# Local attention: one of two score matmul groups moved ahead of a wait

### What does this kernel compute?

```python
q = q * cos * scale + rotate_half(q) * sin * scale     # k likewise with 1/scale
sim = jnp.einsum('bhwid,bhwjd->bhwij', bq, bk)         # bq = q * 8
mask = (i < j) | (i > j + WINDOW) | (j == -1)
sim = jnp.where(mask, -jnp.finfo(sim.dtype).max, sim)
attn = jax.nn.softmax(sim, axis=-1)
out = jnp.einsum('bhwij,bhwjd->bhwid', attn, bv)
x = x + o @ wo
```

### What does the change do?

The wait for the second head's exponential of unit n-2 is replaced by one for the first head's at the start, and the old wait now stands behind the first head's first mask and its first 512 columns (for 640 keys), or all its columns (for fewer). The remaining matmuls keep their order.

```diff
--- before.py
+++ after.py
@@ -1101,11 +1101,10 @@
 
 def pe_unit(pe, e, l, n, ti, hp):
 
+
     g = e.g
     k = nkeys(ti)
     t0 = max(ti - 4, 0) * 128
-    if n > 1:
-        pe.wait_ge(*g.on("fp_exp", l, n - 2, 1))
 
     def mask(side, c0, what, start):
         pe.matmul(out=scores_at(e, n, side, k, c0, c0 + 128), lhsT=e.IDENT, rhs=what, start=start,
@@ -1117,20 +1116,26 @@
                          rhs=kF(e, hp, t0 + c0, c1 - c0, *rows), start=False, stop=True,
                          skip_group_check=True)
 
+    if n > 1:
+        pe.wait_ge(*g.on("fp_exp", l, n - 2, 0))
     if k == 640:
         mask(0, 0, e.OLD, True)
+        scores(0, 0, 512)
+        if n > 1:
+            pe.wait_ge(*g.on("fp_exp", l, n - 2, 1))
         mask(0, 512, e.NEW, True)
         mask(1, 0, e.OLD, False)
         mask(1, 512, e.NEW, True)
         scores(0, 512, 640).then_inc(*g.done("sc_a", l, n))
-        scores(0, 0, 512)
         scores(1, 128, 640)
         pe.wait_ge(*g.on("sc_a", l, n))
         scores(1, 0, 128).then_inc(*g.done("sc_mm", l, n))
     else:
         mask(0, k - 128, e.NEW, True)
+        scores(0, 0, k)
+        if n > 1:
+            pe.wait_ge(*g.on("fp_exp", l, n - 2, 1))
         mask(1, k - 128, e.NEW, True)
-        scores(0, 0, k)
         scores(1, 0, k).then_inc(*g.done("sc_mm", l, n))
```

### What does the profiler show before the change?

One profiled execution on the slowest core, in us unless ns is written; L12 is line 12 of the kernel. 1 busy time (PEld: TensorE's weight loads), 2 busy tenths in 40 slices (PEclk: granted clock), 3 DMA queues, 4 the chain that ended last, 5 costly groups with the idle time before them and its releaser, 6 DMA issues.

```text
span 2145.7 us, 32031 instructions; the slowest of 8 cores (2130.1 to 2145.7 us)
## 1 busy us (share of the span) xinstructions
PE 1830.3 (85%) x11184; PEld 820.1 (38%) x11360; DVE 837.6 (39%) x1132; ACT 850.7 (40%) x1373; POOL 559.5 (26%) x669
## 2 busy tenths in 40 slices
PE   5998888886876776999999999967766999999895
PEld 1443333343332343444344444423333444444342
DVE  0213222112674686222432221856761224423436
ACT  0126777886333676123222100446761223223302
POOL 2004443343263165122001100641651221011001
PEclk8999988897897587999999999985988999999998
DMA  9433011332333577495014431245877874244312
GB/s 135 67 71 69 2 21 41 74 79 67 87 102 82 119 136 136 76 151 99 11 21 78 74 59 37 62 93 122 139 149 108 128 119 79 40 69 79 64 40 79
DMA packets 259274, 175.07 MB, mean 82 GB/s; under 512 B 191452, under 2 KB 203996, under 8 KB 259120
## 3 DMA queue, kind: packets, MB, share of 16 engines
q0 software_dynamic: 47248, 85.65, 25.3%
q1 hardware_dynamic: 211872, 87.38, 17.8%
HBM read 179.95 MB, written 16.78 MB: 92 GB/s over the span
## 4 chain that ended last, share of the span: by engine, by line
PE 67%; ACT 8%; DVE 7%; issue 6%; SPq 5%; DMA 5%; POOL 2%; DVEq 0%; ACTq 0%; POOLq 0%
PE PS L1400 28%; PE PS L1438 15%; ACT AR L556 4%; SPq L1041 4%; PE PS L520 3%; DMA AR<-AR 3%; PE PS L501 3%; PE PS L369 3%; ACT AR L1273 2%; PE PS L360 2%; PE PS L1163 2%; DVE AR L1208 2%; PE PS L844 2%; DMA XT<-xt 2%; PE PS L1116 1%
## 5 line engine op out<-in xcount | busy, mean ns | idle before, releaser
L1400 PE MATMUL PS<-AR 128*128 128x512 bf16 (+1 forms) x2700 | 601.4, 380 | 3.6 <-issue 1.2
L1400 PEld LDWEIGHTS PS<-AR 128*128 128x128 bf16 (+1 forms) x2752 | 268.8, 99 | 324.5 <-issue 11.9
L1438 PE MATMUL PS<-AR 128*128 128x512 bf16 (+1 forms) x1377 | 317.0, 381 | 15.6 <-DVE AR L1564 13.4
L1564 DVE SCALAR_TENSOR_TENSOR AR<-PS,FBIA,AR 128x512 bf16<-128x512 f32 (+1 forms) x176 | 131.9, 750 | 460.5 <-ACT AR L1487 460.4
L556 ACT ACTIVATE AR<-PS 128x1024 bf16<-128x1024 f32 (+1 forms) x320 | 276.8, 899 | 84.0 <-PE PS L501 76.9
L1487 ACT ACTIVATE AR<-PS,FBIA 128x512 bf16<-128x512 f32 (+1 forms) x176 | 120.7, 687 | 444.6 <-PE PS L1400 444.4
L1373 POOL DMA_DIRECT2D AR<-fw1p x172 | 91.7, 539 | 570.1 <-PE PS L1400 492.6
L1273 ACT ACTIVATE AR<-PS,AR 128x640 bf16<-128x640 f32 (+4 forms) x256 | 183.7, 723 | 127.9 <-DVE AR L1208 73.2
L1438 PEld LDWEIGHTS PS<-AR 128*128 128x128 bf16 (+1 forms) x1408 | 132.5, 98 | 201.2 <-issue 58.5
L1208 DVE TENSOR_REDUCE AR<-PS 128x2 f32<-128x1280 f32 (+4 forms) x128 | 169.1, 1322 | 85.5 <-PE PS L1116 84.9
L520 PE MATMUL PS<-AR 128*128 128x65 bf16 x2176 | 127.7, 200 | 33.3 <-DVE AR L583 20.3
(11 more groups left out here) (108 smaller groups left out, 1945.2 us busy)
## 6 DMA issues: line engine op xcount, KB each, us to landing
AR<-fw1p POOLq DMA_DIRECT2D x172, 256.0 KB, 4.6
AR<-fw POOLq DMA_DIRECT2D x42, 256.0 KB, 7.5
XT<-xt SPq DMA_DIRECT2D x4, 2048.0 KB, 13.8
xin_spill<-XT SPq DMA_DIRECT2D x4, 2048.0 KB, 8.6
AR<-rot SPq DMA_DIRECT2D x32, 256.0 KB, 4.4
AR<-AR SPq DMA_DIRECT2D x256, 32.0 KB, 1.8
XT<-xin_spill POOLq DMA_DIRECT2D x4, 2048.0 KB, 14.9
out_xt<-XT SPq DMA_DIRECT2D x32, 256.0 KB, 2.3
```

The source lines that it names most:

```text
L1400: i = pe.matmul(out=bank(e, b0 + gate, 0, 512, 0, m), lhsT=w1(e, i0, gate, dc * 128, m), rhs=h2n(e, hh, dc, ch * 512), start=(dc == 0), st ...
L1438: i = pe.matmul(out=bank(e, b0 + k), lhsT=w2(e, c, (dc + k) * 128, 128, HCS[c]), rhs=u(e, c, ch * 512, 512, HCS[c]), start=(c == 0), stop= ...
L1564: dve.scalar_tensor_tensor(out=u(e, c, ch * 512, 512, hcs), in0=bank(e, b0, 0, 512, 0, hcs), scalar=e.B1A(l, c)[0:hcs], in1=gg(e, k, hcs), ...
```

### How long did it take before?

| | |
|---|---|
| time, median of 3 | 2146.76 us (2145.66 to 2148.16) |
| profiled execution | 2147.39 us; span of its slowest core 2145.7 us |
| spans of the 8 cores | 2130.1 to 2145.7 us |
| TensorE matmul busy | 1830.3 us (85%) |
| VectorE, ScalarE busy | 837.6 us (39%), 850.7 us (40%) |
| masks, line 1111 | 448 matmuls, 55.6 us busy, 80.8 us idle before them |
| exponentials, line 1273 | 256, 183.7 us busy |
| maxima, line 1208 | 128, 169.1 us busy |

### What was predicted before the run?

The two-buffer score ring and TensorE's part of it were taken to set the pace where TensorE waits, TensorE without slack elsewhere. 5 us lost minus 3 gained gave about +2 us: 2149 us, 8 times in 10 between 2141 and 2158.

### Faster or slower?

New time over old: 1.0173, so slower.

| | before | after |
|---|---|---|
| median, 6 runs each | 2147.46 us | 2183.22 us (2181.5 to 2187.95) |
| ratio | | 1.0173, 95% interval 1.0158 to 1.0188 |
| spans of the 8 cores, profiled execution | 2130.1 to 2145.7 us | 2166.3 to 2179.9 us |
| TensorE matmul busy | 1830.3 us | 1929.8 us |
| ScalarE busy | 850.7 us | 852.8 us |

In some executions the cores of one die or of both show a lower clock and take longer, two of the six of before (2219.99 and 2273.72 us) among them; such runs count in the median of this table and in no ratio or range of this document.

A forecast was written before the change was run, and what follows sets the result against it.

The forecast's parts named there:

- That the columns were hidden already, and the mask worth some 0.08 us: Local attention, before the second head's wait: moving the 512 columns saves next to nothing, one mask about 0.08 us.
- the 3 to 5 us forecast: Gain in the 67 units where TensorE waits: 0.04 us a unit over a ring of two, 3 us, perhaps 5.
- That parting the heads costs TensorE time where it has no slack, and that this outweighs the gain: Units where TensorE doesn't wait: the 512 columns stand alone, about 0.20 us each; net about +2 us.
- 0.20 was forecast: Length of the first head's 512 columns standing alone, from four projection matmuls of 512 columns taking 0.81 us.
- That VectorE, ScalarE and slack would take up half to two thirds of the 12 us, leaving 5: Other 61 attention units: nearly full VectorE and ScalarE, and slack elsewhere, absorb half to two thirds of 12 us, leaving 5.
- the 12 us: TensorE time that parting the heads would add over the 61 units where TensorE doesn't wait, before anything absorbs it.
- the 61 units that do not wait: Attention units other than the 67 of 128 in which the mask line idled 75.4 us for the second head's exponential.
- The way named to the other side: If the 512 columns were serial: 0.15 us gained per waiting unit, some 10 us less, 2137 us; faster by over 0.2%: 0.19.
- the ring: Two score buffers in local attention: exponential of unit n-2, scores of unit n, maxima, exponentials; sets the pace where TensorE waits.

### Why was the prediction wrong?

2149 us was forecast, with 2141 to 2158 us as the range; 2183.22 us was measured.

**Main cause.** The change parts two matmuls of 512 columns, one per head, that use different rows of the array and ran at the same time. Apart, each unit takes more TensorE time, and TensorE's clock stays at half (1.2 instead of 2.4 GHz) where it used to recover: 266.1 us of the attention stages at half clock against 184.3 before, and the kernel 1.0173 times as long. With that order alone, and the old wait, the kernel took 1.0236 times the time before; with the split wait alone and the heads adjacent, attention was 6.3 us shorter and the clock as before (that kernel took 1.0049 times as long, by a loss outside of attention that no run here explains). With a mask and the first head's 512 columns done twice, the second time beside the other head's, it took 1.0077 times; with the very same matmuls and the second time apart, 1.0310 times.

**That the columns were hidden already, and the mask worth some 0.08 us.** Right about the columns. The second head's part takes 0.59 us after the change, what all four score matmuls took before it (775.54 to 776.13 us in the profile before), so moving the first head's columns out did not shorten it. The gain came out near its size too, but in part by luck: the units of the second to fourth block without sums or projection, where TensorE mostly waits, gained 4.1 us together (88.6 to 84.5 us), within the 3 to 5 us forecast, while with the mask alone moved ahead they gained only 0.5 us together (88.1 us), though their median distance fell from 2.47 to 2.37 us.

**That parting the heads costs TensorE time where it has no slack, and that this outweighs the gain.** Right in direction. At full clock TensorE's masks and scores of a unit went from 0.90 to 1.17 us, 0.27 us more where 0.20 was forecast. The distance of two units with an output projection grew less than 0.20 us: the medians at full clock went from 2.29 to 2.43 us in the second block and from 2.38 to 2.48 us in the third and fourth. At half clock masks and scores went from 1.19 to 1.84 us, 0.65 us more, a price that the forecast did not have. The Trainium skill, "TensorE: Matmul & The Clock Gate", section "The mechanism", says that matmuls on different tiles of the array overlap; the trace agrees, with two matmuls of 512 columns starting 0.06 us apart before the change (775.55 and 775.61 us) and ending 0.05 us apart (775.94 and 775.99 us).

**That VectorE, ScalarE and slack would take up half to two thirds of the 12 us, leaving 5.** This is the step that failed. The sum was made at full clock, 0.20 us for each of the 61 units that do not wait, and had no term for the clock at all, though the profile before showed 0.71 for a stretch of attention. What was seen as 12 us at most became 37.7 us against the 4.1 us gained (33.8 in all, rounding aside): 17.6 us in the 16 units with layernorm sums, 18.8 in the 46 with a projection, 1.3 in the first block. The sum units alone show how: their clock fell from 0.88 to 0.50, and at half clock TensorE's own work in one is 3.48 us. The chain that ended last holds nothing but TensorE there, so TensorE sets the pace, and VectorE and ScalarE can take nothing of it up. With these 16 units put back as before, 16.1 of their 17.6 us returned and their clock rose from 0.50 to 0.85.

**How the loss divides.** The new order alone, behind the old wait, cost attention 55.8 us, and the early start gave 22.0 of them back. The added TensorE time and the clock can't be parted cleanly, as a slower clock lengthens the added work too. An estimate comes from the kernel with the repeated work and the heads together: with even more columns than the change has, but with 181.5 us at half clock (184.3 before), attention lost 16.7 us, half of what the change lost. By this, at a clock kept, the change would cost about half of its 33.8 us or less, and the rest came with the clock. In the sum units the clock's part is larger: that kernel lost 7.1 us there at a clock of 0.83, the change 17.6 us at 0.50.

**The way named to the other side,** that the columns were serial in the ring and would give 0.15 us a unit, is out: the score part after the wait did not shrink.

What in the order makes the clock stay low is shown only as far as this: at equal work it recovers with the heads together and not with them apart. The kernel with the heads apart also goes once more from masks of 128 rows to scores of 64 rows in a unit. Going between them twice, as the change does, is ruled out as the cause by itself, since the kernel with the heads together does it twice too; a part of it in the rest is not. Why the sum units stay at half clock and others do so less often was not tested.

### To carry to other kernels

Before moving a matmul ahead of a wait, look whether it shares the array with a neighbour on other rows: starts 0.06 us apart and a group that ends sooner than its columns in sequence are the signs. Such a matmul costs next to nothing where it stands, and adds its own length to TensorE's work anywhere else, which is hidden only where TensorE would have waited. And a sum of TensorE time needs the granted clock of each stretch: where the profile shows it changing between its two levels, price the change at both (here 0.27 us a unit at full clock and 0.65 at half), and look for the stretches that change level: there a small addition can cost the higher level as well.

### What did the hardware show unexpectedly?

A TensorE that is busy all the time need not be granted full clock. In the changed kernel it was busy 10.00 of 10 us at a clock of 0.50, before the change 6.37 of 10 us at 0.91 in the same stretch of time; of two kernels that both do a mask and the first head's 512 columns twice, TensorE was busy 13.97 of 14 us at 0.50 with the two heads' columns apart, and 9.09 of 10 us at 1.00 with them together. The Trainium skill, "TensorE: Matmul & The Clock Gate", section "What's actually happening", has the clock depend on how busy TensorE was; these rows don't agree, if busy is read as the share of time with a matmul in flight, and the measurement decides: those two kernels hold the same matmuls, and their order moved the clock.
